# A window-attention and blur kernel on one core: loop form, order of DMA issues, statistics and sums of the group norm, and order of bias matmuls changed

### What is the reference?

```python
# x: (32, 192, 56, 56) f32
def _L0_conv_ref(x, w_qkv, w_proj, b_proj, bias_table, rel_index):   # windows of 7x7, 12 heads of 16
    qkv = jnp.einsum('bchw,oc->bohw', x, w_qkv)
    ...
    dots = jnp.einsum('wnid,wnjd->wnij', q, k) * scale + bias[None]
    attn = jax.nn.softmax(dots, axis=-1)
    out = jnp.einsum('wnij,wnjd->wnid', attn, v)
    ...
    return jnp.einsum('bchw,oc->bohw', out, w_proj) + b_proj[None, :, None, None]

def _L1_conv_ref(x, offset):      # 8 groups of 24 channels: an integer shift, then a 5x5 Gauss kernel
    ...

def _gn(v, G=32, eps=1e-05):      # group norm, 6 channels to a group, no weights
    ...

x = x + _L0_conv_ref(_gn(x), ...)
x = x + _L1_conv_ref(_gn(x), L1_conv_offset)
```

### What does the change do?

- The loop of each engine is written with `nc.Fori` for that engine and `hint_back_edge=True`, in place of `eng.Fori`.
- SyncE: `spread_v` stands ahead of `stack` in a step. The read of the first layer's result, 3/4 in step 1 and 1/4 in step 5, becomes one half in step 5 and one half in step 6, behind the load of the next image. The wait for the output DMAs of the image before goes from `store_x1` to the read in step 5. The first part of the image load has a semaphore of its own, `x_in0`, and waits for the stores of the first layer's result.
- VectorE: the twelve `bn_stats` of the next image, 6 in step 10 and 6 in step 11, become 3 in each of steps 6, 7, 10 and 11. `add_eps` goes from step 15 to 14, and the power on GpSimd from step 16 to 15.
- TensorE: the two small sums over groups of the first norm go from the head of steps 12 and 14, in columns of the score bank `pS`, to the end of steps 12 and 13, in `pQ`.
- TensorE, `shifted`: six bias matmuls first, then the twelve with K and Q; before, each bias matmul had its two behind it.

```diff
--- before.py
+++ after.py
@@ -221,7 +221,7 @@
 
         S = {n: sem(n) for n in (
             "const_in", "setup", "setup_act", "setup_pe",
-            "x_in", "x1_out", "xr_in", "y_out", "stack_q", "stack_k", "stack_t", "vst0", "vst1",
+            "x_in0", "x_in", "x1_out", "xr_in", "y_out", "stack_q", "stack_k", "stack_t", "vst0", "vst1",
             "gn1_bn", "gn2_bn", "gn1_dve", "gn1_pe", "gn1_pool", "gn2_dve", "gn2_pe", "gn2_pool",
             "xnh_a", "xnl_p", "xtl_d",
             "qk_pe", "qk_act", "qk_dve", "v_pe", "v_act", "v_dve",
@@ -229,7 +229,7 @@
             "ones_in", "o_pe", "rden_d", "on_d", "oh_a", "ol_p", "x_pe", "ox_a",
             "pj_pe", "pj_act", "x1_p", "xcm_p", "xcf_p", "xch_a", "xcl_p",
             "c1_pe", "z_act", "z_dve", "c2_pe", "y_dve")}
-        PER = {"x_in": 64, "x1_out": 128, "xr_in": 64, "y_out": 8 * 16, "stack_q": 192 * NCH,
+        PER = {"x_in0": 16, "x_in": 48, "x1_out": 128, "xr_in": 64, "y_out": 8 * 16, "stack_q": 192 * NCH,
                "stack_k": 192 * NCH, "stack_t": 192 * NCH, "gn1_bn": 12, "gn2_bn": 12, "gn1_dve": 8, "gn1_pe": 2, "gn1_pool": 2,
                "gn2_dve": 13, "gn2_pe": 3, "gn2_pool": 1, "xnh_a": 16, "xnl_p": 8,
                "xtl_d": 8, "qk_pe": 24, "qk_act": 24, "qk_dve": 24, "pj_pe": 16, "pj_act": 16,
@@ -365,7 +365,7 @@
             body(Image(-1), False, False, True)
             body(Image(0), False, True, True)
             if images > 2:
-                with eng.Fori(1, images - 1) as i:
+                with nc.Fori(1, images - 1, engines=bass.OrderedEngineSet([eng.engine]), hint_back_edge=True) as i:
                     body(Image(i), True, True, True)
             body(Image(images - 1), True, True, False)
             body(Image(images), True, False, False)
@@ -433,9 +433,6 @@
                 t, h = slice(CHUNK * k, CHUNK * k + CHUNK), k // 2
                 sp.wait_ge(S["x1_p"], nth("x1_p", i, 4 * k + 4))
                 sp.dma_start(scratch[0:CM, t], xm[:, par(i), t]).then_inc(S["x1_out"], 16)
-                if k == EARLY // 2 - 1 and due("y_out", i, 0):
-
-                    sp.wait_ge(S["y_out"], nth("y_out", i, 0))
                 sp.dma_start(scratch[CM:C, t], xt[64 * h:64 * h + 64, par(i), CHUNK * (k % 2):CHUNK * (k % 2) + CHUNK]
                              ).then_inc(S["x1_out"], 16)
 
@@ -448,38 +445,40 @@
 
             def body(i, prev, att, nxt):
                 for p in range(PAIRS):
+                    v = before(v_step, p, prev, att, nxt) if p % PPR == 2 else None
+                    if v:
+                        spread_v(i + v[0], v[1] // 2)
                     qk = before(qk_step, p, prev, att, nxt)
                     if qk and qk[2] % 2:
                         stack(i + qk[0], qk[1], qk[2] // 2)
-                    v = before(v_step, p, prev, att, nxt) if p % PPR == 2 else None
-                    if v:
-                        spread_v(i + v[0], v[1] // 2)
                     if p % PPC == PPC - 1 and p > PPC and att:
                         store_x1(i, p // PPC - 1)
                     if p == 4 and prev:
                         store_x1(i - 1, NCH - 1)
-                    if p == 1 and prev:
-
-                        sp.wait_ge(S["x1_out"], nth("x1_out", i - 1, EARLY * 16))
-                        read_x1(0, EARLY * WS)
                     if p == 5 and prev:
 
                         sp.wait_ge(S["x1_out"], nth("x1_out", i, 0))
-                        read_x1(EARLY * WS, HW)
+                        if due("y_out", i - 1, 0):
+                            sp.wait_ge(S["y_out"], nth("y_out", i - 1, 0))
+                        read_x1(0, HW // 2)
                     if p in (2, 6) and nxt:
 
 
                         taken = EARLY if p == 2 else 12
+                        if p == 2 and due("x1_out", i - 1, EARLY * 16):
+                            sp.wait_ge(S["x1_out"], nth("x1_out", i - 1, EARLY * 16))
                         if due("gn2_bn", i - 1, taken):
                             sp.wait_ge(S["gn2_bn"], nth("gn2_bn", i - 1, taken))
                         if not att:
                             sp.wait_ge(S["setup"], SET_ALL)
                         xi = x[(i + 1).row()].rearrange("c y x -> c (y x)")
                         t = slice(0, EARLY * ROW) if p == 2 else slice(EARLY * ROW, TOK)
-                        sp.dma_start(xm[:, par(i + 1), t], xi[0:CM, t]).then_inc(S["x_in"], 16)
+                        sp.dma_start(xm[:, par(i + 1), t], xi[0:CM, t]).then_inc(S["x_in0" if p == 2 else "x_in"], 16)
                         for h in (0, 1) if p == 6 else ():
                             sp.dma_start(xt[64 * h:64 * h + 64, par(i + 1), :],
                                          xi[CM:C, h * (TOK // 2):(h + 1) * (TOK // 2)]).then_inc(S["x_in"], 16)
+                    if p == 6 and prev:
+                        read_x1(HW // 2, HW)
                     b = blur_step(p, 15, prev)
                     if b is not None and b % 4 == 3:
 
@@ -607,6 +606,8 @@
                     bank, at = hp // 3, PW * (hp % 3)
                     pe.matmul(pT[0:98, bank, at:at + PW], biasT[:, PW * hp:PW * hp + PW], mov[:, :],
                               start=(hp % 3 == 0), stop=False, skip_group_check=True)
+                for hp in range(NHP):
+                    bank, at = hp // 3, PW * (hp % 3)
                     for win in (0, 1):
                         w, a = 2 * q + win, at + NT * win
                         t = q_at(hp, w)
@@ -677,15 +678,6 @@
                     was = before(proj_step, p, prev, att, nxt)
                     for n, q in at(p, 2, prev, att, nxt):
                         attend(i + n, q)
-                    if nxt and p in (12, 14):
-
-                        if att:
-                            pe.wait_ge(S["max_d"], nth("max_d", i, p + 1))
-                        pe.wait_ge(S["gn1_dve"], nth("gn1_dve", i + 1, 2 if p == 12 else 6))
-                        group_sum(1, pS[:, 0, 384:386], gmv[0][:, :, 0] if p == 12 else gv[0]).then_inc(S["gn1_pe"], 1)
-                    if nxt and p in (13, 15):
-
-                        pe.wait_ge(S["gn1_dve"], nth("gn1_dve", i + 1, 3 if p == 13 else 7))
                     for n, q in at(p, -1, prev, att, nxt):
                         scores(i + n, q)
                     if att:
@@ -702,6 +694,8 @@
                             pe.wait_ge(S["pj_act"], nth("pj_act", i + n, 2 * row + tail + 1))
                     if v:
                         values(i + v[0], v[1])
+                    if nxt and p == 14:
+                        pe.wait_ge(S["gn1_dve"], nth("gn1_dve", i + 1, 7))
                     q = qk_step(p, att, nxt)
                     if q:
                         qk(i + q[0], q[1], q[2])
@@ -718,6 +712,12 @@
 
                             pe.wait_ge(S["y_dve"], nth("y_dve", i - 1, 0))
                         project(i + n, row, tail)
+                    if nxt and p in (12, 13):
+
+                        if p == 12 and due("qk_dve", i, 12):
+                            pe.wait_ge(S["qk_dve"], nth("qk_dve", i, 12))
+                        pe.wait_ge(S["gn1_dve"], nth("gn1_dve", i + 1, 2 if p == 12 else 6))
+                        group_sum(1, pQ, gmv[0][:, :, 0] if p == 12 else gv[0]).then_inc(S["gn1_pe"], 1)
                     if prev and p == 5:
 
                         pe.wait_ge(S["pj_act"], nth("pj_act", i - 1, 16))
@@ -1079,9 +1079,9 @@
                     if nxt and p == 12:
                         aggregate(0, i + 1)
                     if nxt and p == 13:
-                        center(0, i + 1, pS[:, 0, 384:386])
-                    if nxt and p == 15:
-                        add_eps(0, i + 1, pS[:, 0, 384:386])
+                        center(0, i + 1, pQ)
+                    if nxt and p == 14:
+                        add_eps(0, i + 1, pQ)
                         dve.tensor_scalar(gneg[:, :], gmean[0][:, :], -1.0, None, ALU.mult).then_inc(S["gn1_dve"], 1)
                     q = before(qk_step, p, prev, att, nxt)
                     if q:
@@ -1128,10 +1128,13 @@
                         for t in range(4):
                             dve.bn_stats(gst[1][:, 8 + t, :],
                                          xt[:, par(i - 1), ROW * t:ROW * t + ROW]).then_inc(S["gn2_bn"], 1)
-                    if nxt and 10 <= p < 12:
+                    if nxt and p in (6, 7, 10, 11):
+                        if p == 6:
+                            dve.wait_ge(S["x_in0"], nth("x_in0", i + 1, 16))
                         if p == 10:
-                            dve.wait_ge(S["x_in"], nth("x_in", i + 1, 64))
-                        for r in range(6 * (p - 10), 6 * (p - 10) + 6):
+                            dve.wait_ge(S["x_in"], nth("x_in", i + 1, 48))
+                        first = {6: 0, 7: 3, 10: 6, 11: 9}[p]
+                        for r in range(first, first + 3):
                             src = xm[:, par(i + 1), ROW * r:ROW * r + ROW] if r < 8 else \
```

(2 more changed lines are left out.)

### What did one profiled run look like?

The page is one execution under the profiler, slowest core; times in us unless marked ns, Lnnn a source line. Parts: engine busy times, 40 slices in busy tenths (PEclk is TensorE's granted clock), DMA queues, the critical chain, the costliest instruction groups (busy, mean ns, idle before and its releaser), DMA issues. The chain is left out here.

```text
span 6614.1 us, 256680 instructions
## 1 busy us (share of the span) xinstructions
PE 5638.0 (85%) x97860; PEld 4650.4 (70%) x97860; DVE 4323.0 (65%) x9677; ACT 3831.3 (58%) x8451; POOL 3947.8 (60%) x4452
## 2 busy tenths in 40 slices
PE   5888888888888888888888888888888888888886
PEld 4777767776777777677767677767777676777775
DVE  4666666766666666667666666666676666666664
ACT  2655555655556565556555565655565556666553
POOL 1466556665556665556665566655566555666565
PEclk9888888988889898889888888888898888998887
DMA  3555665555665556665555655566655556556554
GB/s 80 110 123 122 125 129 121 114 124 121 127 127 116 122 125 126 128 124 111 126 122 119 129 114 119 123 124 128 126 113 125 118 125 131 123 113 126 123 114 76
DMA packets 1371371, 792.20 MB, mean 120 GB/s; under 512 B 1184840, under 2 KB 1234312, under 8 KB 1365768
## 3 DMA queue, kind: packets, MB, share of 16 engines
q1 hardware_dynamic: 1369992, 773.90, 56.0%
HBM read 156.97 MB, written 154.14 MB: 47 GB/s over the span
## 5 line engine op out<-in xcount | busy, mean ns | idle before, releaser
L1188 POOL TENSOR_TENSOR o<-osb,o 128x192 f16<-128x192 f32 x1024 | 590.9, 577 | 1784.1 <-ACT o L830 1755.5
L1182 POOL TENSOR_TENSOR probl<-prob,probh 98x588 f16<-98x588 f32 x1024 | 1340.5, 1309 | 396.7 <-DVE probh L1029 297.9
L628 PE MATMUL pO<-vv,probh 98*49 98x34 f16 x24576 | 1020.8, 225 | 268.4 <-issue 247.7
L628 PEld LDWEIGHTS pO<-vv,probh 98*49 98x49 f16 x24576 | 870.9, 123 | 462.8 <-issue 418.8
L613 PE MATMUL pT<-qst,kst 96*98 96x49 f16 x12288 | 1045.4, 205 | 30.4 <-issue 30.3
L608 PE MATMUL pT<-mov,biasT 128*98 128x98 f16 x6144 | 1014.3, 233 | 51.3 <-ACT om L838 38.2
L613 PEld LDWEIGHTS pT<-qst,kst 96*98 96x98 f16 x12288 | 981.3, 136 | 69.9 <-issue 33.3
L628 PE MATMUL pO<-vv,probl 98*49 98x34 f16 x12288 | 989.7, 228 | 0.0
L608 PEld LDWEIGHTS pT<-mov,biasT 128*98 128x98 f16 x6144 | 842.4, 137 | 147.1 <-issue 71.7
L822 ACT ACTIVATE mov<-pT 12x98 f16<-12x98 f32 x1024 | 247.2, 241 | 1199.5 <-PE pT L597 1196.6
L1014 DVE TENSOR_REDUCE mx<-pS 128x12 f32<-128x588 f32 x1024 | 779.3, 761 | 155.2 <-issue 137.1
(11 more groups left out here) (184 smaller groups left out, 16621.1 us busy)
## 6 DMA issues: line engine op xcount, KB each, us to landing
kst<-kh SPq DMA_DIRECT2D x1536, 98.0 KB, 2.2
qst<-qh SPq DMA_DIRECT2D x1536, 49.0 KB, 2.3
qst<-mix SPq DMA_DIRECT2D x768, 98.0 KB, 2.8
kst<-mix SPq DMA_DIRECT2D x768, 98.0 KB, 2.6
vv<-cv SPq DMA_DIRECT2D x1024, 73.5 KB
out<-xr SPq DMA_DIRECT2D x256, 294.0 KB
xr<-x_scratch SPq DMA_DIRECT2D x64, 882.0 KB
x_scratch<-xm SPq DMA_DIRECT2D x128, 392.0 KB, 3.9
```

Source lines behind the costliest of these rows:

```text
L628: mm = pe.matmul(pO[64 * win:64 * win + NT, OW * hp:OW * hp + OW], b[0:98, p % 2, PW * hp + NT * win:PW * hp + NT * win + NT], vv[:, g % 2 ...
L1182: pool.tensor_tensor(probl[0:98, p % 2, :], prob[0:98, p % 2, :], probh[0:98, p % 2, :], ALU.subtract).then_inc(S["pl_p"], 1)
L1188: pool.tensor_tensor(o16[:, p % 2, C:2 * C], osb[:, p % 2, :], o16[:, p % 2, 0:C], ALU.subtract).then_inc(S["ol_p"], 1)
```

### How long did it take before?

| what | value |
|---|---|
| median of 3 runs | 6606.54 us (6594.92 to 6617.85) |
| the profiled execution, its span | 6615.9 us, 6614.1 us |
| PE (TensorE matmuls) | 5638.0 us busy, 85% |
| PEld (weight loads) | 4650.4 us, 70% |
| DVE (VectorE) | 4323.0 us, 65% |
| ACT (ScalarE) | 3831.3 us, 58% |
| POOL (GpSimd) | 3947.8 us, 60% |
| mean granted clock of TensorE | 0.881 of full speed |
| DMA | 792.20 MB, mean 120 GB/s, 1184840 of 1371371 packets under 512 B |

### What was expected?

TensorE was taken to set the pace, about 202 us an image; ended pauses and their low clock win 394 us, less 50 us given back, so 6606 - 344 gives 6262 us, range 6090 to 6450.

### Did it help?

Faster: a run takes 3.0% less time than it did.

| what | before | after |
|---|---|---|
| median | 6608.65 us (4 runs) | 6406.16 us (4 runs, 6401.73 to 6416.5) |
| ratio of after to before | | 0.9697, 95% interval 0.9677 to 0.9718 |
| the profiled execution, its span | 6615.9, 6614.1 us | 6416.5, 6414.7 us |
| mean granted clock of TensorE | 0.881 | 0.893 |
| packets of the instruction queue q14 | 525 | 324 |

The kernel before ran once more beside the kernel after, so its median is of 4 runs here. The kernel became 202 us faster, 6.7 us for each of 30 images. The engines do the same work in less time; here are the busy rows of the page after (busy us, share of the span, instructions).

A forecast was written before the change was run, and what follows sets the result against it.

The forecast's parts named there:

- the loop mark: At the loop's turn: fetches the loop's start early, winning half of 126 us of waits and 25 us of clock.
- the order of SyncE's stream: SyncE's spread and residual read: 198 us from ending the wait for V, less 50 us for bunched transfers.
- The wait for V in step 6 goes, with its low clock: TensorE near step 6: spread ahead of stack and read out of step 1 win 120 us, plus 78 us of clock.
- Half the residual, the image and the other half leave in one bunch: SyncE, steps 5 and 6: bunched transfers, with GpSimd and VectorE nearly as full, give back 50 us.
- The wait for the small sums: First group norm: TensorE's recurring wait for the bunched statistics goes, winning 48 us and about 60 us of clock.
- The bias matmuls: TensorE, `shifted`: the bias matmuls keep their number and size, so reordering them wins nothing.
- Slower, at 6716 us: Turn and step 6: mark does nothing, bunch delays spread and stacks; two 5.1 us waits per image; chance 0.04.

### Why was the prediction right in direction and range, and too large in size?

The forecast was 6262 us, 344 us less than before; the measured time was 6406 us, 202 us less, inside 6090 to 6450 us. **The main cause of the gain is the end of pauses of TensorE. The move of the residual's read out of step 1 (with the wait for the output transfers) is worth 151 us where the stack stays in front, 6500 against 6349 us; the new order of spread and stack takes 57 us of that back; the loop mark is worth 56 to 65 us. The shortfall has two large parts: the order of SyncE's stream brought 90 to 94 us in place of 148, as the second half of the residual now comes late, and the statistics and sums brought 6 to 29 us in place of 108.** The mark, 56 to 65 us in place of 88, is the third. Taken back one at a time the three give 152 to 188 of the 202 us; the rest is not put down to any part.

- *The wait for V in step 6 goes, with its low clock: 120 + 78 = 198 us.* Right in mechanism and nearly in size: the wait was 109.9 us in 24, the forecast having put some of the turn's time to it, and steps 6 to 11 are 6.0 us an image shorter than with all of SyncE's order taken back, 180 us in 30 images. The prediction named both the order and the read; the runs part them. With the stack alone back in front the kernel took 6349 us and no wait for V came back. With the reads back in steps 1 and 5, and the wait for the output transfers back in the store, it took 6520 us, and TensorE waited 170.2 us for a stack in place of V; with the stack in front as well it took 6500 us, and V was late by 99.9 us. So it was the read, not the order. The output wait, 3.2 us a time in SyncE's stream, went with the reads and was not run apart. Issuing the spread first made the kernel slower, by 57 to 65 us. SyncE then waits 509.6 us for V, against 151.1 with the stack first, while a stack is ready; why this costs so much is argued from the later issue of the residual, not shown.
- *Half the residual, the image and the other half leave in one bunch: take off 50 us.* This term was mis-sized. The second half landed after GpSimd wanted it in 30 images, 6.0 us each time (179.6 us); TensorE's waits for GpSimd rose from 164.0 to 301.7 us. Steps 12 to 15 took 29.64 us against 25.33 with SyncE's order as before: 4.3 x 30 = 129 us given back, not 50. Read ahead of the image load, these steps took 24.85 us. The prediction looked for a late spread or stack, not at when the blur wants its residual.
- *The wait for the small sums: 48 + 60 = 108 us.* Mis-sized as well: with statistics and sums alone put back the kernel took 6435 us, 29 us more by the medians and 6 by the ratios, which can't be told from none. The 48 us did leave TensorE's waits, but with the residual late TensorE waits for GpSimd in the same two steps, and in that run the wait for the sums stayed away although they were back in place. The 60 us of clock rested on no row and did not come: the mean granted clock of steps 12 and 13 was 0.76 and 0.68 before and 0.72 and 0.68 after. That the sums are worth more without the late residual is suggested and not shown: mark, statistics and bias order together, with SyncE's order as before, gained 0.0167 of the time, 110 us, of which the mark is 56 to 65.
- *The bias matmuls: nothing.* The trace shows no difference: from the start of the first to that of the last matmul of `shifted` it takes some 765 ns in either order (medians of 1024; means 891 before and 884 after). It wasn't run by itself.
- *Slower, at 6716 us, if the mark does nothing and the bunch delays spread and stacks.* Neither came; no wait for V is left in step 6, the waits for a stack are 26.4 us in 24, and the bunch delayed the residual.

That the late read is a matter of one shared stream was tested: read ahead of the image load, GpSimd's wait fell to 71.1 us, and VectorE waited 200.3 us for the image, for 6474 us in all. In both runs the one of the two transfers that was issued second was the late one: the residual in the kernel after, by GpSimd's 194.1 us, and the image here, by VectorE's 200.3 us, which were 10.7 in the kernel after.

### What carries over to other kernels?

When a large transfer is moved out of the way of one consumer, look up who wants its data next and how late it may land. Here four orders of one stream put the lateness on V (6500 us), on a stack (6520), on the next image (6474) or on the residual (6406). In a stream like SyncE's here, where a wait for one transfer's data stands ahead of all that follows, try first what is ready first, not what is wanted first: with V in front its waits for V were 509.6 us against 151.1, and the order by readiness was 57 us faster. Terms that end in the same steps need not add: with the statistics and small sums taken back, TensorE's wait for the sums stayed at 23.4 us in place of the 70.1 before, beside 274.6 us of waits for GpSimd.

### What did the runs show of the hardware?

- The mark halved the pause at this loop's turn and did not end it: 4.5 us a time at TensorE without it, 2.4 us with it, for bodies of some 3,000 matmuls. It took 201 of 525 packets off the instruction queue q14.
- A pause of 4.58 us (TensorE in one image of the kernel after) was followed by granted clocks of 0.50, 0.84, 0.50 and 0.53 in four stretches of 5 us, although TensorE was busy for all of the last two (3.16, 3.76, 5.00 and 5.00 us).
- An issue of four transfers of 73.5 KB each, 3.4 us with no read just ahead, took 11.30 us right behind the read of the residual (the kernel with the reads back): the stream was held up in issuing too, not only in landing.
